# Six vector steps fewer in the second layer norm and routing of an attention and mixture-of-experts kernel

**Profiler page.** How to read it: one execution, slowest core, us unless ns; L and a number is a source line. 1 busy time by engine, 2 the same in 40 slices (tenths; PEclk the granted TensorE clock), 3 DMA queues, 4 the chain that set the end, 5 groups by cost and what they waited for, 6 DMA issues and landing times.

```text
span 1165.3 us, 19994 instructions
## 1 busy us (share of the span) xinstructions
PE 1065.2 (91%) x5869; PEld 846.6 (73%) x5870; DVE 662.7 (57%) x1367; ACT 577.0 (50%) x924; POOL 108.3 (9%) x222
## 2 busy tenths in 40 slices
PE   6999989998865189999999999999999999999995
PEld 4665546564421168888899998899999999988994
DVE  6953616660572455575664447776444544677864
ACT  3477998989697234333433333443332332345441
POOL 1000002220233200010010001001000100010101
PEclk9999999999977589999999999999999999999998
DMA  9840001210122532343233224434222522253430
GB/s 303 302 168 0 38 0 73 74 73 0 74 110 88 176 119 84 108 146 121 75 130 131 72 72 161 148 114 150 72 72 74 179 79 81 92 194 108 147 115 23
DMA packets 79513, 126.53 MB, mean 109 GB/s; under 512 B 7765, under 2 KB 40661, under 8 KB 79473
## 3 DMA queue, kind: packets, MB, share of 16 engines
q1 hardware_dynamic: 69025, 100.01, 25.5%
q0 software_dynamic: 8336, 26.01, 6.1%
q10 hardware_dynamic: 2112, 0.01, 0.1%
HBM read 91.62 MB, written 37.90 MB: 111 GB/s over the span
## 4 chain that ended last, share of the span: by engine, by line
PE 58%; DVE 2%; issue 2%; DMA 2%; POOL 0%; ACT 0%; DVEq 0%; POOLq 0%; SPq 0%; ACTq 0%
PE PS L1424 30%; PE PS L1473 27%; DMA xin<-dispatched 2%; PE PS L1412 1%; DVE y_out L1130 1%; DVE hh L1087 0%; DVE xl L1107 0%; POOL out_dram L493 0%; DVE y_out L1117 0%; ACT relu_out L682 0%; DMA dispatched<-x_all,slot_idx 0%; DVE w2l L1078 0%; PE PS L1439 0%; DVE hx L1101 0%; ACT xh L687 0%
## 5 line engine op out<-in xcount | busy, mean ns | idle before, releaser
L682 ACT ACTIVATE relu_out<-PS,b1T 128x512 f32<-128x512 f32 (+1 forms) x256 | 137.7, 581 | 439.0 <-PE PS L1424 371.8
L585 ACT ACTIVATE h_ring<-featT,txtT 128x512 f32<-128x512 f32 (+1 forms) x400 | 247.2, 708 | 23.1 <-PE PS L1322 22.5
L1424 PE MATMUL PS<-xh,w1h 128*128 (+2 forms) x704 | 234.8, 334 | 7.6 <-DVE xl L1107 5.5
L1424 PE MATMUL PS<-xl,w1h 128*128 (+2 forms) x704 | 234.0, 332 | 0.0
L1424 PE MATMUL PS<-xh,w1l 128*128 (+2 forms) x704 | 233.9, 332 | 0.0
L1087 DVE CAST hh<-relu_out 128x512 fp32r<-128x512 f32 x192 | 82.0, 427 | 257.3 <-ACT relu_out L682 257.3
L1473 PE MATMUL PS<-w2h,hh 128*128 128x512 f32 x506 | 202.4, 400 | 0.0
L1473 PE MATMUL PS<-w2l,hh 128*128 128x512 f32 x506 | 197.9, 391 | 0.0
L1473 PE MATMUL PS<-w2h,hl 128*128 128x512 f32 x506 | 197.5, 390 | 0.0
L1424 PEld LDWEIGHTS PS<-xh,w1h 128*128 128x128 f32 x704 | 133.4, 189 | 17.3 <-issue 10.1
L1424 PEld LDWEIGHTS PS<-xl,w1h 128*128 128x128 f32 x704 | 133.5, 190 | 6.7
(11 more groups left out here) (193 smaller groups left out, 1089.4 us busy)
## 6 DMA issues: line engine op xcount, KB each, us to landing
w1s<-in_L_ffn_w_dram SPq DMA_DIRECT2D x64, 512.0 KB, 4.3
w2s<-in_L_ffn_w_dram SPq DMA_DIRECT2D x64, 512.0 KB, 3.6
dispatched<-blank POOLq DMA_DIRECT2D x1, 10320.0 KB, 32.8
xin<-dispatched SPq DMA_DIRECT2D x7, 1290.0 KB, 7.5
x_all<-in_x_dram SPq DMA_DIRECT2D x8, 1024.0 KB, 13.6
out_dram<-x_all SPq DMA_DIRECT2D x8, 1024.0 KB, 4.8
b2wide<-in_L_ffn_b_dram SPq DMA_DIRECT2D x8, 256.0 KB, 8.4
xin<-dispatched SPq DMA_DIRECT2D x5, 258.0 KB, 4.1
```

What stands on the lines that cost most here:

```text
L585: ins = act.activation(h_ring[:, slot, c, :].rearrange("p k s -> p (k s)"), featT[bb % 2][:, c, :], ACT.Tanh, bias=txtT[:, c, bb, col])
L682: ins = act.activation(relu_out[:, f, cols], src, ACT.Relu, bias=b1T[:, ds(j * QF + f, 1)])
L1424: ins = pe.matmul(dst, wt[k][:, c, f * P:(f + 1) * P], xt[:, ds(e % 2, 1), c, a:z].rearrange("p k n -> p (k n)"), start=(c == 0 and m == 0 ...
```

**Old kernel.**

| what | before |
|---|---|
| device time, median of 3 runs | 1166.47 us (1166.32 to 1166.71) |
| profiled execution: its time; span of its records | 1167.12 us; 1165.3 us |
| PE, DVE, ACT, POOL busy | 91%, 57%, 50%, 9% of the span |
| chain that ended last | PE 58%, of it the experts' two products L1424 and L1473 30% and 27% |
| PE busy in 375 to 385, 385 to 395, 395 to 405 us | 0.84, 0.49, 1.93 us |
| granted TensorE clock in the same stretches | 0.50 of full |
| last `second_rows` | from 378.63 us, scaling of the rows ends at 386.35 us |
| last counts read by VectorE; GpSimd starts on them | 386.26 us; 386.61 us |
| first expert product | 412.00 us |

**Task.**

```python
def attention(features, textual, masks, ...):
    h = tanh(txt_proj[:, None, :, :] + feat_proj[:, :, None, :] + b)
    att = softmax(einsum('bftd,d->bft', h, w) + masked, axis=-1)
    txt_h = einsum('bft,btd->bfd', att, textual)
    w_s = tanh(einsum('bfd,od->bfo', txt_h, Wcw) + bcw)      # one number per token
    b_s = tanh(einsum('bfd,od->bfo', txt_h, Wcb) + bcb)
    return w_s * features + b_s

def experts(h, ...):
    logits = x @ gate_w.T + gate_b
    idx, top_prob = argmax(softmax(logits)), max(softmax(logits))
    pos = running count of idx among the tokens - 1
    keep = pos < 640
    buf[idx, pos] += x * keep
    eout = relu(buf @ w1 + b1) @ w2 + b2
    return eout[idx, pos] * top_prob * keep

x = x + attention(layernorm(x), ...)
x = x + experts(layernorm(x), ...)
```

**Change tried.** In `rsqrt`, three Newton steps of three operations each become one cubic step of four operations and one square step of three. The equality of logit and maximum and the product with the expert order become one operation on the shifted logits, which compares them with zero. The token numbers are no longer kept in a tile of VectorE's and copied for each batch; GpSimd writes them for all batches into column D + 3 of `x_all` with one iota in the prelude.

```diff
-        tokid = sb("tokid", [P, NI])
...
-            pool.iota(tokid[:, :], pattern=[[P, NI]], base=0, channel_multiplier=1,
+            pool.iota(x_all[:, :, :, D + 3], pattern=[[S, B], [P, NI]], base=0, channel_multiplier=1,
                       allow_small_or_imprecise_dtypes=True).then_inc(s_const, 1)
...
-                for _ in range(3):
-                    chain.link(dve.tensor_tensor(t0, y, y, ALU.mult))
-                    chain.link(dve.scalar_tensor_tensor(t1, t0, -0.5, v, ALU.mult, ALU.mult))
-                    chain.link(dve.scalar_tensor_tensor(y, t1, 1.5, y, ALU.add, ALU.mult))
+                chain.link(dve.tensor_tensor(t0, y, y, ALU.mult))
+                chain.link(dve.tensor_tensor(t1, t0, v, ALU.mult))
+                chain.link(dve.scalar_tensor_tensor(t0, t1, -10.0 / 3.0, t1, ALU.add, ALU.mult))
+                chain.link(dve.scalar_tensor_tensor(y, t0, 5.0, y, ALU.add, ALU.mult))
+                chain.link(dve.tensor_tensor(t0, y, y, ALU.mult))
+                chain.link(dve.scalar_tensor_tensor(t1, t0, -0.5 * 0.375 ** 3, v, ALU.mult, ALU.mult))
+                chain.link(dve.scalar_tensor_tensor(y, t1, 1.5 * 0.375, y, ALU.add, ALU.mult))
...
-                dve.tensor_copy(x_all[:, bb, :, D + 3], tokid[:, :])
...
-                ep.link(dve.tensor_tensor(eq[:, :, :], lg[:, :, :], top_wide, ALU.is_equal))
-                ep.link(dve.tensor_tensor(eq[:, :, :], eq[:, :, :], erev[:, None, :].broadcast_to([P, NI, E]), ALU.mult))
+                dve.wait_ge(s_lgd, bb + 1)
+                ep.link(dve.scalar_tensor_tensor(eq[:, :, :], lgd[bb % 2][:, :, :], 0.0,
+                                                 erev[:, None, :].broadcast_to([P, NI, E]), ALU.is_equal, ALU.mult))
...
-                ep.link(dve.tensor_scalar(pos[:, 3, :], tokid[:, :], float(S), None, ALU.add))
-                ep.link(dve.tensor_copy(tokid[:, :], pos[:, 3, :]))
```

**Predicted.** The prediction took the unoverlapped path behind the last batch's second rows as the bound: 0.99 us there, 0.25 us from ScalarE's wait, up to 0.1 us against, about 1.2 us gained: 1165.3 us, range 1163.2 to 1166.9.

**After the run.** The edit hardly moved the run time (-0.46%).

| | before | after |
|---|---|---|
| device time, median | 1166.93 us (1163.17 to 1169.05) | 1160.77 us (1158.28 to 1166.60) |
| ratio after to before | | 0.9954 (95%: 0.9943 to 0.9965), which is 5.4 us less (4.1 to 6.7) |
| profiled execution: its time; span | 1167.12 us; 1165.3 us | 1162.83 us; 1161.1 us |
| DVE instructions, busy | 1367, 662.7 us | 1311, 655.7 us |
| first expert product starts | 412.00 us | 407.72 us |

Faster by four to five times the 1.2 us of the prediction, and outside its range. Between single executions the time wanders by 5.9 us in the kernel before and by 8.3 us in the changed one, so the medians and the ratio carry the result, and a trace is read by intervals inside it.

The account below looks back on a forecast made before the run.

Parts of the forecast that it names:

- Price of the steps: Last batch's second rows on VectorE: 0.20 us per linked step, 0.08 for the unlinked token copy, 0.99 us in all.
- End of the chain: Behind the last batch's second rows: nothing overlaps, so every VectorE step removed starts GpSimd earlier by its own time, 0.99 us.
- In the other batches the same microsecond mostly has slack: Second rows of the other batches: TensorE is busy with the projection during these VectorE steps, so only 0.25 us is gained.
- ScalarE's wait between batches 6 and 7: ScalarE stood 0.25 us for batch 6's shifted logits, then ran its keys without a gap; removing this wait gains 0.25 us.
- Prelude: Inverse roots before the batches lie beside a busy TensorE: nothing gained, up to 0.1 us lost to the wider token write.
- the feared loss: Expert product blocks behind the last batch: two more at low TensorE clock would cost 3.8 us, giving 1169.1 us.

**Why the prediction was wrong.**

**Main cause.** VectorE's steps were on the path at the turn from every batch to the next, not only behind the last one. The kernel became 5.4 us faster (4.1 to 6.7). With the new steps everywhere but in the last batch's second rows it was 4.4 us faster (2.7 to 6.1), with them in the last batch's alone 0.9 us (between 2.1 faster and 0.4 slower).

**Price of the steps: right.** The prediction took 0.99 us per call of the second rows from the step distances on VectorE, 0.20 us for a linked step (one that is waited for) and 0.08 for an unlinked one. Measured in the last batch, from the last gates to the last counts: 8.35 us before, 7.37 after, 0.98.

**End of the chain: right.** It said that all of this is gained behind the last batch, since GpSimd starts only when VectorE has scaled the rows and read the counts. It was: from that read to the first expert product it took 25.74 us before and after.

**"In the other batches the same microsecond mostly has slack": wrong, and this is the step that failed.** The argument was that TensorE is busy with the next projection while VectorE does these steps. But what counts is which of the two finishes last. After the second rows, VectorE has to fetch the features, the logit rows and the transposed rows of a later batch, 7.9 us of copies, and TensorE's next transposes and its next projection need those. In the turn from batch 4's scores to batch 5's the projection ended at 250.56 us and VectorE came to fetch it at 251.22, late by 0.66 us; from there VectorE ran without a gap to the next batch's first score copy at 259.13, where TensorE's next projection waited 0.16 us for the last of the copies. The trace of before showed this: from the scaling of the rows to that score copy no VectorE line has idle time ahead of it. ScalarE's waits for TensorE were read as TensorE's own pace, but TensorE was paced by VectorE's copies: with the change ScalarE's two waits at the head of batch 5's keys went from 1.60 and 0.96 us to 1.28 and 0.71, together 0.57 us, which is what the turn lost (28.42 to 27.85 us, from batch 4's last score copy to batch 5's second).

**How much each turn gave, and why not 0.99 us.** Five turns hold the second rows of batches 0 to 4. They are read here at full clock in two kernels, one with the old steps in batches 0 to 6, the other with the new ones there. From the last score copy to the fetch of the next features they were shorter by 0.74, 0.64, 0.52, 0.59 and 0.59 us: 12.67 to 11.93, 12.92 to 12.28, 12.95 to 12.43, 12.97 to 12.38 and 12.99 to 12.40 us. Up to the next batch's second score copy, which holds what is lost again behind the fetch, the first four were shorter by 0.56, 0.59, 0.48 and 0.53 us. The rest of the 0.99 us is hidden, since now the projection ends last: VectorE waits up to 0.41 us for it.

**ScalarE's wait between batches 6 and 7: right place, a third of the size.** The prediction counted the 0.25 us for which ScalarE stood for batch 6's shifted logits. From batch 6's last score copy to the start of ScalarE's last run of keys it was 22.22 us before (22.21 or 22.22 in five executions with the old steps) and 21.46 after, 0.76 us less, and ScalarE then took 29.5 us for these keys without a gap in both: the steps of two calls lie ahead of those logits, and the 0.22 us that ScalarE stood behind the wait went with it.

**The sum.** With 0.59 us for the fifth turn it is 2.7 + 0.8 + 1.0 = 4.5 us, inside the 4.1 to 6.7 of the measurement, and near the 4.3 us by which the two profiled executions differ. What the remaining 0.9 us is stays open. The changed kernel had a mean granted clock of 0.965 or more in 11 of 22 executions (median 1159.03 us), the kernel before in 2 of the 19 that ran beside the experiments (1163.36 and 1163.37 us), which is again 4.3 us apart; so part of the 5.4 us may be how often each kernel met that clock. No run tests this.

**The turning point is shown from both sides.** With five linked steps added to the old steps in batches 0 to 4 the turn grew from 28.42 to 29.48 us and the kernel by 5.4 us (3.7 to 7.0): while VectorE comes last, every step is paid in full. With four more steps taken out of the changed kernel in the same batches the turn stayed at 27.86 us and the ratio at 0.9954; VectorE only waited 1.13 us instead of 0.27 for the projection.

**Prelude: nothing came of it, as predicted.** Nothing was counted for its shorter inverse roots. The changed kernel's profile even lost 0.8 us there, but the unchanged kernel lost as much when run again: its first block of 32 products took 10.39 us, against 9.45 in its first profile. What makes this block longer in some executions is open. The wide token write takes 0.18 us instead of 0.12.

**Clock: the feared loss did not come.** The prediction's worst case was two more product blocks at low clock behind the last batch. The two blocks there took 14.68 us before and 14.28 after. The block of 7.36 us that the prediction took for one at low clock was so only in part: the granted clock over 412 to 419 us was 0.75, and over the 8.53 us of the changed kernel's first block (407.7 to 416 us) 0.64. The low clock does move about: in the profile of before it fell on the end of one key group of batch 2 (granted clock 0.50 over 170 to 172 us) and its score copy came 0.85 us late (9.95 us of VectorE idle ahead of it, 9.10 where the clock was full), in the profile of after this happened in batch 5 (0.50 over 292 to 293 us, 9.96 us idle). The Trainium skill, "TensorE: Matmul & The Clock Gate", section "Part 1: The HAM clock gate (the "warmup" mystery)", says that the gate's window runs free of the kernel's start, so that the change of clock at the start comes at another place from run to run. These falls of the clock, later in the kernel, likewise came in batch 2 in one execution and in batch 5 in another.

**What to carry to other kernels.**

A second engine that is busy beside a chain does not prove that the chain has slack. At each hand-over compare the two ends: when the producer's last instruction ends and when the consumer's queue comes to fetch it; a consumer line without idle time ahead of it, behind a producer that ended earlier, says that the consumer's steps are on the path, once per turn of the loop. And a step removed there pays only until the producer ends last: here 0.5 to 0.6 of 0.99 us.

**What the runs showed of the hardware.**

- The dependent small steps on VectorE cost their latency: 0.20 us from start to start with a wait between them (4 elements in each partition, 0.16 us each), 0.08 us where the next step doesn't wait. The Trainium skill, "VectorE: DVE Perf Modes", section "The DRAIN you can't avoid", reports that eight copies took the same time with a semaphore after each as with one at the end. Here the linked pair is 0.12 us longer than the unlinked one, so for steps this small the measurement differs: more than half of a linked step's price is there only where the next step waits for it. No run takes out a wait alone.
- The same kernel's time wanders by 6 us of 1167, and at least part of this is where TensorE's low clock falls: one key group was 0.85 us longer when the granted clock was 0.50 at its end (score copies 10.65 us apart in place of 9.80). A single run can't tell differences of a few tenths of a per cent in this kernel; the turn from batch 4 to batch 5 agreed to 0.03 us in four executions with the old steps (28.39 to 28.42 us), the other turns at full clock to 0.1 us.
